# Step 0 of a fast-multiply FFN kernel: unit rows in other buffers, waits per product, and an earlier reload of FT

**Trace summary.** How to read it: one execution, slowest core, us unless ns; L and a number is a source line. 1 busy time by engine, 2 the same in 40 slices (tenths; PEclk the granted TensorE clock), 3 DMA queues, 4 the chain that set the end, 5 groups by cost and what they waited for, 6 DMA issues and landing times.

```text
span 1611.7 us, 25812 instructions
## 1 busy us (share of the span) xinstructions
PE 1517.3 (94%) x9411; PEld 816.5 (51%) x9411; DVE 1350.5 (84%) x2256; ACT 626.2 (39%) x1026; POOL 638.3 (40%) x509
## 2 busy tenths in 40 slices
PE   5667999999989999999969999999999999999998
PEld 4544555555544555555535555555555554555553
DVE  6766999999889999999957888888888888888874
ACT  5654444444444444444423322333322233332221
POOL 2544565556546666555622212222221222222222
PEclk9788999999999999999989999999999999999999
DMA  5333555555655655555596334434333443443442
GB/s 201 115 136 101 162 160 170 156 152 172 173 154 175 186 163 161 168 163 148 174 410 227 112 85 133 138 112 123 117 99 103 138 136 101 125 120 83 126 109 72
DMA packets 169567, 235.95 MB, mean 146 GB/s; under 512 B 71898, under 2 KB 88794, under 8 KB 167130
## 3 DMA queue, kind: packets, MB, share of 16 engines
q1 hardware_dynamic: 167426, 219.63, 45.5%
q10 hardware_dynamic: 2016, 14.68, 2.2%
HBM read 147.83 MB, written 86.43 MB: 145 GB/s over the span
## 4 chain that ended last, share of the span: by engine, by line
PE 75%; DVE 14%; issue 5%; DMA 2%; ACT 2%; POOL 0%; SPq 0%; POOLq 0%; DVEq 0%; ACTq 0%
PE bank_x L1372 9%; PE bank_x L1373 8%; PE bank_x L1374 8%; PE bank_y L1374 8%; PE bank_y L1372 8%; PE bank_y L1373 8%; PE bank_z L1372 3%; PE bank_z L1373 3%; PE bank_z L1374 3%; PE bank_h L1372 2%; PE bank_h L1374 2%; PE bank_h L1373 2%; DVE t_sums L1031 2%; PE bank_c L1372 2%; PE bank_c L1373 2%
## 5 line engine op out<-in xcount | busy, mean ns | idle before, releaser
L588 POOL TENSOR_TENSOR x_res<-x_res,t_sums 128x512 f32<-128x512 f32 x256 | 349.8, 1369 | 862.8 <-DVE t_sums L1035 703.7
L1372 PE MATMUL bank_x<-TT,s_parts 128*128 128x512 f16 x768 | 294.8, 384 | 8.9 <-issue 7.3
L1373 PE MATMUL bank_x<-TT,s_parts 128*128 128x512 f16 x768 | 294.3, 383 | 0.0
L1374 PE MATMUL bank_x<-TT,s_parts 128*128 128x512 f16 x768 | 293.8, 383 | 0.0
L1372 PE MATMUL bank_y<-TT,s_parts 128*128 128x512 f16 x768 | 291.1, 379 | 0.3 <-ACT p_copies L692 0.3
L1373 PE MATMUL bank_y<-TT,s_parts 128*128 128x512 f16 x768 | 291.1, 379 | 0.0
L1374 PE MATMUL bank_y<-TT,s_parts 128*128 128x512 f16 x768 | 291.1, 379 | 0.0
L692 ACT ACTIVATE p_copies<-bank_x,y_inv 128x512 f32<-128x512 f32 x128 | 87.7, 685 | 428.9 <-PE bank_x L1374 327.2
L1035 DVE TENSOR_TENSOR t_sums<-t_sums,inv_w 128x512 f32<-128x512 f32 x256 | 231.0, 902 | 8.8
L1006 DVE TENSOR_TENSOR s_parts<-a_full,s_parts 128x512 f16<-128x512 f32 x224 | 194.0, 883 | 38.3 <-ACT s_parts L677 38.3
L560 POOL TENSOR_TENSOR x_res<-x_res,BT 128x512 f32<-128x512 f32 x128 | 207.6, 1622 | 35.7 <-DMA x_res<-in_x_dram 34.2
(11 more groups left out here) (222 smaller groups left out, 2765.2 us busy)
## 6 DMA issues: line engine op xcount, KB each, us to landing
x<-in_x_dram SPq DMA_DIRECT2D x32, 1024.0 KB, 5.9
x_res<-in_x_dram SPq DMA_DIRECT2D x128, 256.0 KB, 4.0
part_scratch<-x_res SPq DMA_DIRECT2D x128, 256.0 KB, 3.1
x_res<-part_scratch SPq DMA_DIRECT2D x128, 256.0 KB, 4.0
out_dram<-x_res SPq DMA_DIRECT2D x128, 256.0 KB, 2.9
wt_scratch<-late_words SPq DMA_DIRECT2D x64, 224.0 KB, 3.2
TT<-wt_scratch ACTq DMA_DIRECT2D x14, 1024.0 KB, 12.4
x_parts<-in_L_ffn_W_base_dram SPq DMA_DIRECT2D x20, 512.0 KB, 6.6
```

The source lines that it names most:

```text
L588: nc.gpsimd.tensor_tensor(XR[:, xr_slot(m), :], XR[:, xr_slot(m), :], TM[:, m % 2, :], ALU.add).then_inc(r_added, 1)
L1372: nc.tensor.matmul(dst, lhs[0], rhs[0], start=start, stop=False, skip_group_check=chained)
L1373: nc.tensor.matmul(dst, lhs[0], rhs[1], start=False, stop=False, skip_group_check=chained)
L1374: return nc.tensor.matmul(dst, lhs[1], rhs[0], start=False, stop=stop, skip_group_check=chained)
```

**Old kernel.**

- median of the runs: 1611.98 us
- the profiled execution: 1613.44 us, span 1611.7 us
- mean granted TensorE clock: 0.976
- TensorE matmul busy: 1517.3 us (94%)
- VectorE busy: 1350.5 us (84%)
- ScalarE busy: 626.2 us (39%)
- GpSimd busy: 638.3 us (40%)
- chain that ended last: PE 75%, DVE 14%, issue 5%, DMA 2%, ACT 2%

**Reference program.**

```python
w = weights[subjects]                                   # 32 x 128 x 128
y = jnp.einsum('bct,bcd->bdt', x, w)                    # "cond"
result = jnp.einsum('bnd,od->bno', y, W_base) + b_base  # 2048 x 2048
logits = jnp.einsum('bnd,ed->bne', y, W_gate)
# softmax, top 2 of 8, normalised -> route_w
h = jnp.einsum('bnd,erd->bner', y, A)
delta = jnp.einsum('bner,eor->bno', h * route_w[..., None], B)
out = x + result + delta * SCALING
```

**Change tried.** Rows of units 4 to 7 go into other buffers (`X`, `AF`, `XP`, `AF`) with eight semaphores in place of four, and are asked for in another order. The first products of step 0 wait only for the parts of W that they read. The staged A, gate, B and F change places in `late`, and the second half of FT is staged in `XP`. `x` of step 1 is loaded behind unit 4, and scaled before unit 7's sums. At step 15 the loads of `FT` and `h0` are issued ahead of the slices of W.

```diff
         def rows_of(g, i):
-            return (early_rows if g < NU // 2 else late_rows)[(2 * g + i) % 4]
+            if g < NU // 2:
+                return early_rows[(2 * g + i) % 4]
+            return (X, af_rows, xp_rows, af_rows)[g - NU // 2][:, i, :]
...
-        g_staged = late[1].bitcast(F32)[0:E]
+        g_staged = late[2].bitcast(F32)[0:E]
...
-        b_transposed = late[6].bitcast(F32)
-        junk = late[2]
+        b_transposed = late[3].bitcast(F32)
+        junk = late[1]
...
-        FT_second = late[1][:, 0:3 * 2 * C4 * HW].rearrange("p (f s n) -> p f s n", f=3, s=2)
+        FT_second = XP[:, :, :, :].rearrange("p a b n -> p (a b n)")[:, 0:3 * 2 * C4 * HW].rearrange(
+            "p (f s n) -> p f s n", f=3, s=2)
...
# SyncE, step 0
+            sp.wait_ge(xp_lo, 2)
+            load_rows(4)
...
-            sp.wait_ge(xp_lo, 2)
-            load_x(1)
-            sp.wait_ge(cond_done, 4)
+            sp.wait_ge(s_lo, NPROD)
             load_rows(5)
-            sp.wait_ge(s_lo, NPROD)
-            load_rows(4)
             sp.wait_ge(b_lo, 1)
             sp.dma_start(bt_dram, BT_first).then_inc(bt_out, 16)
             sp.wait_ge(f_lo, 2)
             sp.dma_start(ft_dram, FT_second.rearrange("p f s n -> p (f s n)")).then_inc(ft_out, 16)
             sp.wait_ge(w_tr, 4 * 5)
+            load_x(1)
+            sp.wait_ge(ft_out, 16)
             load_rows(6)
             store_tile(0)
...
# SyncE, steps
+                if n == NP - 1:
+                    sp.wait_ge(h_done, NP)
+                    sp.wait_ge(ft_out, 16)
+                    sp.dma_start(FT[:, :, :, :].rearrange("p f s n -> p (f s n)"), ft_dram).then_inc(ft_in, 16)
...
+                    if n == NP - 1 and j == 0:
+                        sp.wait_ge(bg_out[H0_PIECE], piece_turn(NU - 1, C4 - 2, 1))
+                        sp.wait_ge(h_out, 16)
+                        sp.dma_start(h0[:, :, :].rearrange("p b n -> p (b n)"), h_dram[0]).then_inc(h_in, 16)
...
-                    if n == NP - 1 and j == 1:
-                        for part in range(2):
-                            sp.wait_ge(bg_out[piece(NU - 1, C4 - 1, part)], piece_turn(NU - 1, C4 - 1, part))
-                        sp.wait_ge(bg_out[piece(NU - 1, C4 - 2, 1)], piece_turn(NU - 1, C4 - 2, 1))
-                        sp.wait_ge(h_out, 16 * NP)
-                        sp.dma_start(h0[:, :, :].rearrange("p b n -> p (b n)"), h_dram[0]).then_inc(h_in, 16)
-                        sp.wait_ge(h_done, NP)
-                        sp.wait_ge(ft_out, 16)
-                        sp.dma_start(FT[:, :, :, :].rearrange("p f s n -> p (f s n)"), ft_dram).then_inc(ft_in, 16)
...
# ScalarE, step 0
+            sum_rows(4)
             act.wait_ge(g_tr, 1)
...
-            act.wait_ge(ft_out, 16)
-            act.wait_ge(bt_out, 16)
-            w_upper_first(4)
...
# VectorE, step 0
+            s_lower(0, S4)
+            s_lower(0, S3)
+            w_scales(4)
             dve.wait_ge(b_hi, 1)
             nc.vector.scalar_tensor_tensor(out=BT_first[:, O:2 * O], in0=b_transposed, scalar=b_scale[:, :],
                                            in1=BT_first[:, 0:O], op0=ALU.mult, op1=ALU.subtract).then_inc(b_lo, 1)
-            s_lower(0, S4)
-            s_lower(0, S3)
+            w_sums_and_lower(4)
+            w_scales(5)
+            dve.wait_ge(w_sum_lo, 4 * (NU // 2))
+            finish(0, 0, C11)
             find_maxima(1)
-            w_scales(4)
-            features(0)
-            finish(0, 0, C11)
+            w_sums_and_lower(5)
             find_top(1)
-            w_scales(5)
-            w_sums_and_lower(4)
+            w_scales(6)
             finish(0, 0, C12)
-            w_scales(6)
-            w_sums_and_lower(5)
+            w_sums_and_lower(6)
             finish(0, 0, C21)
             finish(0, 0, C22)
             w_scales(7)
-            w_sums_and_lower(6)
+            scale_x(1)
             w_sums_and_lower(7)
-            scale_x(1)
             split_x_lo(1, 0)
             split_x_lo(1, 1)
+            features(0)
+            finish(0, 1, C11)
             s_lower(1, A11)
-            finish(0, 1, C11)
...
# TensorE
+                if n == 0:
+                    unit = NU // 2 * (s + 1) - 1
+                    if q == 0:
+                        pe.wait_ge(w_lo, 3 * unit + 1 + s)
+                    elif q == 1:
+                        pe.wait_ge(w_lo, 3 * unit + 3)
+                        pe.wait_ge(w_sum_lo, 4 * unit + 1)
+                    elif q == 3:
+                        pe.wait_ge(w_sum_lo, 4 * unit + 3)
+                    elif q == 4:
+                        pe.wait_ge(w_sum_lo, 4 * unit + 4)
...
             cond(0, U_A12)
+            product(0, 0, 0)
             cond(0, U_A22)
...
-            pe.wait_ge(w_lo, 3 * (NU // 2))
-            pe.wait_ge(w_sum_lo, 4 * (NU // 2))
-            pe.wait_ge(a_copied, 4)
-            product(0, 0, 0)
             product(0, 0, 1)
-            pe.wait_ge(f_lo, 1)
-            pe.wait_ge(w_inv, NU // 2)
-            make_features(0)
-            product(0, 0, 2)
-            pe.wait_ge(f_full, 2)
-            transpose_maxima(1)
             spread(4)
             w_quad(4, 0)
             w_quad(4, 1)
+            product(0, 0, 2)
             product(0, 0, 3)
+            pe.wait_ge(a_copied, 4)
+            product(0, 0, 4)
             w_quad(4, 2)
             w_quad(4, 3)
-            spread_maxima(1)
-            product(0, 0, 4)
+            product(0, 0, 5)
             spread(5)
             w_quad(5, 0)
             w_quad(5, 1)
-            product(0, 0, 5)
+            product(0, 0, 6)
+            pe.wait_ge(f_full, 2)
+            transpose_maxima(1)
             w_quad(5, 2)
             w_quad(5, 3)
-            product(0, 0, 6)
             w_quads(6)
+            spread_maxima(1)
             w_quads(7)
-            pe.wait_ge(w_lo, 3 * NU)
-            pe.wait_ge(w_sum_lo, 4 * NU)
+            pe.wait_ge(f_lo, 1)
             pe.wait_ge(w_inv, NU)
+            make_features(0)
             for q in range(NPROD):
                 product(0, 1, q)
-                if q < 4:
-                    cond(1, (U_A11, U_S1, U_A12, U_A22)[q])
+                if 0 < q < 5:
+                    cond(1, (None, U_A11, U_S1, U_A12, U_A22)[q])
```

More of the change, by code:

```diff
@@ L160, in adaln_ffn_kernel @@
         early_rows = [xr_rows[:, 1, :], xr_rows[:, 2, :], bias[:, 0:KH], bias[:, KH:2 * KH]]
-        late_rows = [af_rows[:, 0, :], af_rows[:, 1, :], xp_rows[:, 0, :], xp_rows[:, 1, :]]
         def rows_of(g, i):
-            return (early_rows if g < NU // 2 else late_rows)[(2 * g + i) % 4]
+            if g < NU // 2:
+                return early_rows[(2 * g + i) % 4]
+            return (X, af_rows, xp_rows, af_rows)[g - NU // 2][:, i, :]
         slot_rows = SO[:, :, :, :, :].rearrange("p s a c n -> p s (a c n)").bitcast(F32)
@@ L203, in adaln_ffn_kernel @@
         a_staged = late[0].bitcast(F32)
-        g_staged = late[1].bitcast(F32)[0:E]
+        g_staged = late[2].bitcast(F32)[0:E]
         b_staged = late[4].bitcast(F32)
         b_columns = late[5].bitcast(F32)
-        b_transposed = late[6].bitcast(F32)
-        junk = late[2]
+        b_transposed = late[3].bitcast(F32)
+        junk = late[1]
         F_WORDS = 2 * C4 * HW
-        F12 = [late[2 + k].bitcast(F32)[:, 0:F_WORDS].rearrange("p (c n) -> p c n", n=HW) for k in range(2)]
-        F21 = [late[2 + k].bitcast(F32)[:, F_WORDS:F_WORDS + C4 * HW].rearrange("p (c n) -> p c n", n=HW)
-               for k in range(2)]
+        F12 = [late[q].bitcast(F32)[:, 0:F_WORDS].rearrange("p (c n) -> p c n", n=HW) for q in (T1, T3)]
+        F21 = [late[q].bitcast(F32)[:, F_WORDS:F_WORDS + C4 * HW].rearrange("p (c n) -> p c n", n=HW)
+               for q in (T1, T3)]
         BT_first = late[4]
-        FT_second = late[1][:, 0:3 * 2 * C4 * HW].rearrange("p (f s n) -> p f s n", f=3, s=2)
+        FT_second = XP[:, :, :, :].rearrange("p a b n -> p (a b n)")[:, 0:3 * 2 * C4 * HW].rearrange(
+            "p (f s n) -> p f s n", f=3, s=2)
         idx_in = sem("idx_in")
@@ L218, in adaln_ffn_kernel @@
         wc_in = sem("wc_in")
-        stage_in = [sem(f"stage{i}_in") for i in range(4)]
+        stage_in = [sem(f"stage{i}_in") for i in range(8)]
         a_in = sem("a_in")
@@ L364, in tile_of @@
             return c // 2, s * KH + (c % 2) * Q
+        H0_PIECE = piece(NU - 1, C4 - 2, 1)
+        assert H0_PIECE == 1
         block = ctx.enter_context(nc.Block())
@@ L384, in load_rows @@
                     o = s * KH + i * Q + r * P
-                    at = (2 * g + i) % 4
+                    at = (2 * g + i) % 4 + 4 * (g // (NU // 2))
                     sp.dma_start(rows_of(g, i), w_base[o:o + P, k * KH:(k + 1) * KH]).then_inc(stage_in[at], 16)
@@ L459, in _ @@
             sp.wait_ge(w_tr, 4 * 5)
+            load_x(1)
+            sp.wait_ge(ft_out, 16)
             load_rows(6)
             store_tile(0)
```

(70 more changed lines are left out.)

**Outcome.** Change in run time: -0.45%.

| | before | after |
|---|---|---|
| median | 1611.12 us (10 runs) | 1604.33 us (10 runs) |
| ratio, 95% interval | | 0.9955, 0.9946 to 0.9965 |
| the profiled execution, span | 1613.44, 1611.7 us | 1604.97, 1603.2 us |
| mean granted TensorE clock | 0.976 | 0.979 |

The kernel is 0.45% faster, some 7 us, where I forecast 21 to 22. Both traces follow the same work, so one can subtract the start of the same instruction in each. That is the lead of the changed kernel. A unit's spread is the first thing that TensorE does for it: it hands the unit's row scales to all partitions.

What follows compares the result with a forecast made beforehand. TensorE was taken to set the time from step 1 on, standing still only in step 0 and at the turn to step 16; 1612.0 - 10.5 - 11 = about 1590 us, between 1579 and 1602.

Steps and rivals of the forecast that it cites:

- 10.5 us in step 0: Step 0, preparation of units 4 to 7: three waits go away, 17.5 us, less 7 us given back.
- 11 us at the turn from step 15 to step 16: Step 16: features start at 843.7 instead of 852.4 us, 8.7 us, plus two or three from unblocked tile traffic.
- VectorE is all that binds at step 16: Step 16, FT landing early: VectorE ends step 15's last tile at 843.7 us, needs 9.85 us from features to scaled route weights.
- three waits of the chain: Step 0: unit 4's rows (5.90 us), unit 7's rows (6.27 us), region 1's first product behind GpSimd (5.38 us) go away, 17.5 us.
- gave back 7 us: Step 0: x of step 1 loads about 9 us late, units 5 to 7 move behind it, VectorE's splits run into region 1.

Runs made afterwards that it cites:

- the turn's part alone: The kernel before with only the early loads of FT and h0 at step 15: 1608.41 us, ratio 0.9978.
- step 0's part alone: The changed kernel with the loads of FT and h0 at step 15 put back where they were: 1606.78 us, ratio 0.9971.

**Why the prediction was wrong.**

I forecast 1590 us (1579 to 1602) from two gains, 10.5 us in step 0 and 11 us at the turn from step 15 to step 16. The measured ratio is 0.9955 (0.9946 to 0.9965), 1604.33 us. The direction and both places were right; both sizes were not. With the turn's part alone the kernel took 1608.41 us (ratio 0.9978, about 3.5 us), with step 0's part alone 1606.78 us (0.9971, about 4.7 us).

**The main cause: at step 16 the wait for FT became a wait for BT.** The step that failed is the forecast that, once FT comes early, VectorE is all that binds at step 16, so that 11 us are kept. The early load of FT, the feature operand, did take away TensorE's 15.4 us, and VectorE did bind next, with a wait of 3.8 us for the route weights; at that point the changed kernel led by 17.7 us, 5.3 us of it from step 0, so the 11 us were there. But the first delta of step 16 also needs BT, the 1 MB operand of the LoRA part, which the sync queue loads only after it has waited for tile stores, and those took 9 to 12 us while the DMA engines were full. BT was asked for at 849.2 us and landed at 858.3; TensorE stood ready at 853.2, waited 5.3 us and ran that delta and over half of a product behind it at half clock, which cost about 2 us more. I had the load in view as part of the kernel and never asked when it would land once everything ahead of it came 20 us sooner; in the kernel before, BT landed at 865.1 us and TensorE reached that delta at 868.95 us, so BT was no limit, by 3.9 us. With BT's load alone put two tiles earlier in the queue, the changed kernel took 1598.03 us (ratio to before 0.9921, 0.9904 to 0.9938): 6.3 us less, and no wait for BT. Against step 0's part alone (0.9971) that is a gain of 8.0 us at the turn, 3 us short of the 11. The other losses between the fourth product and region 1 are the 3.8 us for the route weights, which a forecast bound by VectorE contains, and 1.7 us of half clock behind it, which it did not.

**Tile stores and W's slices share the DMA engines.** From 800 to 845 us the changed kernel moves 404 GB/s at a DMA share of 1.02; a 256 KB store, whose median over the run is 3.0 us, has a median of 12.3 us between 800 and 847 us. The W slices are issued on ScalarE's queue, the stores on the sync queue. The Trainium skill, DMA: Bandwidth & Descriptors, section Issuing engines are not separate DMA queues, says that DMAs started by different engines run on the same 16 DMA engines and interleave; by that rule the trace agrees. What the order inside the sync queue decides is which loads have to wait for such a store before they are issued at all; BT's was one.

**Step 0: three waits of the chain are not three gains.** Step 0 prepares W in eight units, and units 4 to 7 make region 1, the second half of each step's products. The forecast took three waits of the kernel before as gains, 5.90 us (unit 4's rows), 6.27 us (unit 7's rows) and 5.38 us (the first product of region 1 behind GpSimd's low parts), 17.5 us in all, and gave back 7 us, mostly for x of step 1 arriving late. The load of x cost nothing: VectorE found its maxima at 92.0 us without a wait. The sum is what failed. TensorE spread unit 4's row scales over the partitions, its first work for a unit, 15.3 us earlier (71.23 against 86.55 us), more than I counted, but unit 5's 7.1 us, unit 6's 6.8 us and unit 7's not at all (123.15 against 123.09 us). Between units 4 and 5 TensorE ran three products ahead of unit 4's last transposes, for which VectorE waited 6.2 us. Between units 6 and 7 ScalarE copied unit 6 before it summed unit 7's rows, and VectorE finished two tiles before unit 7's scales. The first product of region 1 then started at 132.96 us, 4.2 us earlier, by its own looser wait (with 2.8 us of features, that stood elsewhere before, now just ahead of it).

**It was the order of the queues, not the amount of work.** With unit 7's sums, scales, copies and low parts moved ahead of other work in their queues, on top of the change, the first product of region 1 started at 122.7 us, the features of step 1 were written 12.0 us earlier than in the kernel before (6.5 us with the change as it was), and the kernel took 1597.88 us (ratio to before 0.9907, 0.9891 to 0.9922). With only the sums and scales moved, ScalarE's splits of x, which wait for VectorE, held unit 7's copies until 123.4 us, and the kernel took 1602.85 us (0.9950, 0.9932 to 0.9968): an order loses its gain at the first queue that keeps the old one. With only the looser waits of region 1's products, on the kernel before, it took 1608.53 us (0.9975), so these waits give more than half of step 0's gain by the medians, though the intervals would allow less or all of it. The cause of the loss between units 4 and 5 is read from the trace; no run isolated it.

**How the miss adds up.** The forecast of 11 us against the 3.5 measured at the turn is 7.5 us, of which BT explains 5.5 to 6.3; 10.5 against 4.7 in step 0 is 5.8 us. Together 13.3 of the 14.3 us between 1590 and 1604.33.

**What to carry to other kernels.**

When a long wait is taken away, list every operand that the freed stretch reads, find when each was issued and landed, and move those times as the new schedule will: here the next wait was a load that had landed 3.9 us before it was needed. Waits that lie on one chain in a pipeline over units need not add up; follow one unit after the other through each in-order queue, and see whether the lead of the first reaches the last. Place a load in its issuing queue by when its buffer comes free, not behind stores whose landing it doesn't need.

**What was unexpected of the hardware.**

The same small instruction on VectorE, a bitwise and on 128 x 2 words, took 0.17 us at 104.88 us and 1.19 us at 120.04 us in the changed kernel; at the second, GpSimd was adding two tiles (119.94 us, 2.48 us). The seven small instructions that make a unit's scales took 1.5 us for unit 6, but 3.7 us for unit 5 and 4.2 us for unit 7, so some 2.7 us of unit 7's delay lie in these instructions. Six of these fourteen took 0.8 to 1.2 us, and each of the six ended within 0.1 us of the end of one of GpSimd's additions, as if it had waited for it (1.19 us from 120.04 us ends at 121.23; the addition ends at 121.20). A reciprocal at 121.26 us, just behind, took 0.17 us although GpSimd was adding. Which resource they share, no run here shows.

After TensorE's 3.85 us of waiting at 845 us, its next matmuls of 512 columns came 0.43 us apart, then 0.22 us from 849.1 us: half clock for eight of them, 1.7 us on top of the wait. Behind the 5.3 us of waiting for BT ten came 0.4 us apart. The Trainium skill, TensorE: Matmul & The Clock Gate, section Part 1: The HAM clock gate (the "warmup" mystery), says that the clock is halved when the engine has been idle; here the trace agrees, and each of these two waits cost TensorE more than its length.
